# In-place means for the last groups, and mixing in idle banks between forward streams

### What does this kernel compute?

```python
y = jnp.fft.irfft2(u_f * k_f, s=(fft_size, fft_size))[..., :L, :L]
x = y + x * bias[:, None, None]
f1 = haar2d(x)
acc = jnp.zeros_like(f1[:, :conv_w.shape[1]])
for i in range(v.shape[0]):
    f3 = f1 * v[i]
    f4 = jnp.einsum('bchw,oc->bohw', f3, conv_w[i])
    f5 = jnp.sign(f4) * jax.nn.relu(jnp.abs(f4) - tau[i])
    acc = acc + f5
y = haar2d(acc, inverse=True)
return y + x
```

### What does the change do?

The mixing of groups 28 and 30 of each image writes banks 1 and 2 in place of 4 and 5. The upper and the lower edge exchange that come last (n = 1 and 3) leave out the last two groups of their half and are placed two steps earlier; the rows of the two groups left out are combined on partition 0 by three VectorE operations, `couple_upper` in step `end + 7` and `couple_near` in step `end + 39`. The turn of the lower half waits for `near_ready`.

```diff
--- before.py
+++ after.py
@@ -11,6 +11,7 @@
 EMB, ORDER = 33, 64
 UNITS = CH // 2
 ITEMS = P // 4
+NEAR = 2
 EDGE = P + 2
 NET = 2 * SIDE + 4 * ORDER + 4
 PAD = 2 * SIDE
@@ -64,6 +65,12 @@
 def spec_bank(k):
 
     return B_COEF if k >= N_ITEMS - ITEMS - 1 and k % 2 else B_SPEC
+
+
+def mix_banks(k):
+
+    b, j = divmod(k, 2 * ITEMS)
+    return B_ROWS if j in (ITEMS - 4, ITEMS - 2) else B_MIX
 
 
 def cols_bank(v):
@@ -116,7 +123,7 @@
     load_at, turn_at = {}, {}
     for b in range(BATCH):
         end = last_forward_step(b)
-        for n, last_item in enumerate((end - 11, end + 4, end + 22, end + 37)):
+        for n, last_item in enumerate((end - 11, end + 4 - NEAR, end + 22, end + 37 - NEAR)):
             load_at[last_item + 2] = (b, n)
             turn_at[last_item + 3] = (b, n)
     return load_at, turn_at
@@ -227,6 +234,9 @@
         edge_ready = sem("edge_ready")
         edge_back = sem("edge_back")
         side_step = sem("side_step")
+        upper_step = sem("upper_step")
+        near_step = sem("near_step")
+        near_ready = sem("near_ready")
         split_ready = sem("split_ready")
         turned_ready = sem("turned_ready")
         cols_psum = sem("cols_psum")
@@ -295,13 +305,15 @@
 
                 h, part = divmod(n, 2)
                 a = 2 + part * 2 * (ITEMS // 2)
-                e = 2 * ITEMS if part else a + 2 * (ITEMS // 2)
+                e = 2 * (ITEMS - NEAR) if part else a + 2 * (ITEMS // 2)
                 return coef[0:1, h, block, a:e, :, :].rearrange("p g c r -> p g (c r)"), e - a
 
             def load_edge(b, n):
                 h, part = divmod(n, 2)
-                sp.wait_ge(thresholded, b * 2 * ITEMS + (h * (ITEMS + 1) + (ITEMS // 2, ITEMS - 1)[part]))
+                sp.wait_ge(thresholded, b * 2 * ITEMS + (h * (ITEMS + 1) + (ITEMS // 2, ITEMS - 1 - NEAR)[part]))
                 after(sp, edge_back, 32 * (4 * b + n))
+                if n == 0:
+                    after(sp, near_ready, b)
                 if n == 1:
                     sp.wait_ge(coarse_ready, b + 1)
                 if n == 2:
@@ -382,6 +394,8 @@
                 pe.wait_ge(img_loaded[first], 16 * (img_nth[u] + 1))
                 pe.wait_ge(x_loaded[u % 2], 16 * (u // 2 + 1))
                 after(pe, rows_ready, u)
+                if u and u % (2 * UNITS) == 0:
+                    pe.wait_ge(scaled, u // (2 * UNITS) * 2 * ITEMS - ITEMS - 1)
                 near = toep_x[:, u % 2, :, SIDE - 1:P - 1:-1]
                 far = toep_x[:, u % 2, :, P - 1::-1]
                 for c in range(2):
@@ -432,9 +446,12 @@
                 last.then_inc(spec_psum, 1)
 
             def mix_channels(k):
-                v = ps[:, B_MIX:B_MIX + 2, :].rearrange("p g (i r b c) -> p g i r b c", i=PAR, r=2, b=NBLK)
+                v = ps[:, mix_banks(k):mix_banks(k) + 2, :].rearrange("p g (i r b c) -> p g i r b c", i=PAR, r=2, b=NBLK)
                 pe.wait_ge(spec_ready, k + 1)
-                after(pe, scaled, k)
+                after(pe, scaled, users(mix_banks, k))
+                if mix_banks(k) == B_ROWS:
+                    pe.wait_ge(rows_ready, (k // (2 * ITEMS) + 1) * 2 * UNITS)
+                    pe.wait_ge(conv_ready, (k // (2 * ITEMS) + 1) * 2 * UNITS)
                 for g in range(2):
                     for qb in range(NBLK):
                         for gp in range(2):
@@ -446,6 +463,8 @@
             def inv_cols(v):
                 pe.wait_ge(turned_ready, v + 1)
                 after(pe, cols_ready, users(cols_bank, v))
+                if v == LAST + 1:
+                    pe.wait_ge(scaled, (BATCH - 1) * 2 * ITEMS + ITEMS - 1)
                 for c in range(2):
                     for m in range(NBLK):
                         last = mm(ps[:, cols_bank(v), (c * NBLK + m) * P:(c * NBLK + m + 1) * P],
@@ -521,7 +540,7 @@
                 if h == 0:
                     act.wait_ge(split_ready, b + 1)
                 else:
-                    act.wait_ge(thresholded, (b + 1) * 2 * ITEMS)
+                    act.wait_ge(near_ready, b + 1)
                 act.wait_ge(edge_back, 32 * (4 * b + 2 * h + 2))
                 after(act, cols_psum, v - 1)
                 nc.scalar.copy(turned[:, v % 2, :, :, :].rearrange("p c b (g r) -> p c (b g) r", r=2),
@@ -598,7 +617,7 @@
                 after(dve, thresholded, k - 2)
                 _, h, q = item_place(k)
                 V.tensor_tensor(mixed[:, k % 3, :].rearrange("p (m g c) -> p g m c", g=2, c=CH),
-                                ps[:, B_MIX:B_MIX + 2, :].rearrange("p g (m c) -> p g m c", c=CH),
+                                ps[:, mix_banks(k):mix_banks(k) + 2, :].rearrange("p g (m c) -> p g m c", c=CH),
                                 v_sb[:, h * ITEMS + q, :].rearrange("p (g m) -> p g m", g=2).unsqueeze(3).to_broadcast([P, 2, 8, CH]),
                                 ALU.mult).then_inc(scaled, 1)
 
@@ -634,13 +653,32 @@
                 V.tensor_copy(coarse[0], pair_sum[:, :, :]).then_inc(ready, 1)
 
             def combine_edge(b, n):
-                rows_n = 2 * (ITEMS // 2 - n % 2)
+                rows_n = 2 * (ITEMS // 2 - n % 2 * (1 + NEAR))
                 dve.wait_ge(edge_loaded, 32 * (4 * b + n + 1))
                 V.tensor_tensor(edge[0:rows_n, 2, :], edge[0:rows_n, 0, :], edge[0:rows_n, 1, :], ALU.add)
                 V.tensor_tensor(edge[0:rows_n, 3, :], edge[0:rows_n, 0, :], edge[0:rows_n, 1, :], ALU.subtract
                                 ).then_inc(edge_ready, 1)
 
+            near = [coef[0:1, 1, m, 2 * (ITEMS - NEAR):2 * ITEMS, :, :].rearrange("p g c r -> p (g c r)") for m in range(NBLK)]
+            near_sum = edge[0:1, :, :].rearrange("p a n -> p (a n)")[:, 0:NEAR * 2 * 2 * CH]
+
+            def couple_near(b):
+
+                dve.wait_ge(thresholded, (b + 1) * 2 * ITEMS)
+                V.tensor_tensor(near_sum, near[0], near[1], ALU.add).then_inc(near_step, 1)
+                V.tensor_tensor(near[1], near[0], near[1], ALU.subtract).then_inc(near_step, 1)
+                dve.wait_ge(near_step, 2 * b + 2)
+                V.tensor_copy(near[0], near_sum).then_inc(near_ready, 1)
+
             side = [coef[0:1, :, m, 0:2, :, :].rearrange("p h g c r -> p h (g c r)") for m in range(NBLK)]
+            upper = [coef[0:1, 0, m, 2 * (ITEMS - NEAR):2 * ITEMS, :, :].rearrange("p g c r -> p (g c r)") for m in range(NBLK)]
+
+            def couple_upper(b):
+
+                V.tensor_tensor(near_sum, upper[0], upper[1], ALU.add).then_inc(upper_step, 1)
+                V.tensor_tensor(upper[1], upper[0], upper[1], ALU.subtract).then_inc(upper_step, 1)
+                dve.wait_ge(upper_step, 3 * b + 2)
+                V.tensor_copy(upper[0], near_sum).then_inc(upper_step, 1)
 
             def couple_sides(b):
 
@@ -662,8 +700,15 @@
                 if step + 1 in item_at:
                     scale(item_at[step + 1])
                 for b in range(BATCH):
+                    if step == last_forward_step(b) + 7:
+                        dve.wait_ge(edge_back, 32 * (4 * b + 2))
+                        dve.wait_ge(thresholded, b * 2 * ITEMS + ITEMS - 1)
+                        couple_upper(b)
+                    if step == last_forward_step(b) + 39:
+                        dve.wait_ge(edge_back, 32 * (4 * b + 4))
+                        couple_near(b)
                     if step == last_forward_step(b) + 8:
-                        dve.wait_ge(edge_back, 32 * (4 * b + 2))
+                        dve.wait_ge(upper_step, 3 * b + 3)
                         couple(b, lambda: dve.wait_ge(thresholded, b * 2 * ITEMS + ITEMS + 1), split_step, side_step)
                         couple_sides(b)
                 if step in edge_turn_at:
```

### Where does the old version spend its time?

The page is one execution under the profiler, slowest core; times in us unless marked ns, Lnnn a source line. Parts: engine busy times, 40 slices in busy tenths (PEclk is TensorE's granted clock), DMA queues, the critical chain, the costliest instruction groups (busy, mean ns, idle before and its releaser), DMA issues.

```text
span 1961.8 us, 45506 instructions
## 1 busy us (share of the span) xinstructions
PE 1828.5 (93%) x16912; PEld 1694.6 (86%) x16912; DVE 1494.9 (76%) x1886; ACT 1475.3 (75%) x2564; POOL 1259.7 (64%) x772
## 2 busy tenths in 40 slices
PE   5989998899989999899998999989998999988879
PEld 4889997799979999889987999879997999977767
DVE  3435668799966767899994677879996667789978
ACT  2666777788857777788885777878885777778866
POOL 1335888766745676876782666786664576687850
PEclk9999999999999999999999999999999999989989
DMA  6998775577777888567777888757777788824347
GB/s 191 278 267 235 223 223 152 155 219 221 233 245 235 246 257 247 158 199 230 216 227 241 247 249 258 217 153 229 216 227 256 226 256 246 252 98 157 120 139 244
DMA packets 291512, 426.18 MB, mean 217 GB/s; under 512 B 25888, under 2 KB 159584, under 8 KB 291296
## 3 DMA queue, kind: packets, MB, share of 16 engines
q1 hardware_dynamic: 291296, 423.27, 71.1%
HBM read 287.67 MB, written 134.48 MB: 215 GB/s over the span
## 4 chain that ended last, share of the span: by engine, by line
PE 70%; DVE 12%; issue 7%; DMA 7%; ACT 2%; SPq 1%; POOL 1%; DVEq 0%; ACTq 0%; POOLq 0%
PE ps L442 11%; PE ps L402 9%; PE ps L451 9%; PE ps L393 9%; PE ps L429 7%; PE ps L415 7%; PE ps L392 5%; PE ps L404 5%; PE ps L430 5%; PE ps L459 5%; DMA toep_y<-taps_dram 3%; DVE mixed L600 3%; DVE mixed L607 2%; DVE cols L616 2%; DVE conv L592 1%
## 5 line engine op out<-in xcount | busy, mean ns | idle before, releaser
L685 POOL TENSOR_TENSOR rest<-conv,parts 128x512 f32<-128x512 f32 x256 | 404.9, 1582 | 475.9 <-ACT parts L493 441.7
L692 POOL TENSOR_TENSOR mixed<-mixed,t_sb 128x1024 f32<-128x1024 f32 x256 | 524.4, 2048 | 156.3 <-ACT mixed L517 154.5
L607 DVE SCALAR_TENSOR_TENSOR mixed<-mixed,signs 128x1024 f32<-128x1024 f32 x256 | 424.2, 1657 | 4.0 <-POOL mixed L692 3.8
L592 DVE SCALAR_TENSOR_TENSOR conv<-img,bias_sb,ps 128x256 f32<-128x256 f32 x512 | 222.4, 475 | 194.4 <-PE ps L404 175.0
L393 PE MATMUL ps<-toep_x,img 128*128 128x128 f32 x2048 | 337.5, 277 | 9.2 <-DMA toep_x<-taps_dram 6.0
L699 POOL TENSOR_TENSOR coef<-mixed 128x512 f32<-128x512 f32 x256 | 341.9, 1335 | 3.5 <-DVE mixed L607 3.5
L442 PE MATMUL ps<-mix,spec 64*128 64x128 f32 x4096 | 303.6, 288 | 37.1 <-DVE mixed L600 31.2
L402 PE MATMUL ps<-toep_y,rows 128*128 128x256 f32 x1024 | 311.4, 386 | 19.9 <-DVE conv L592 13.8
L600 DVE TENSOR_TENSOR mixed<-ps,v_sb 128x1024 f32<-128x1024 f32 x256 | 310.3, 1212 | 7.8 <-PE ps L442 7.8
L442 PEld LDWEIGHTS ps<-mix,spec 64*128 64x128 f32 x4096 | 255.4, 191 | 69.1 <-issue 36.2
L451 PE MATMUL ps<-inv_half,turned 128*128 128x128 f32 x2048 | 279.1, 281 | 33.6 <-DVE cols L616 22.1
(11 more groups left out here) (48 smaller groups left out, 2845.3 us busy)
## 6 DMA issues: line engine op xcount, KB each, us to landing
toep_y<-taps_dram SPq DMA_DIRECT2D x256, 256.0 KB, 4.6
conv_dram<-conv SPq DMA_DIRECT2D x256, 256.0 KB, 5.2
img<-in_x SPq DMA_DIRECT2D x128, 512.0 KB, 5.5
done<-conv_dram SPq DMA_DIRECT2D x214, 256.0 KB, 5.0
out<-done SPq DMA_DIRECT2D x214, 256.0 KB, 4.8
img<-in_x SPq DMA_DIRECT2D x128, 256.0 KB, 4.2
toep_x<-taps_dram SPq DMA_DIRECT2D x128, 256.0 KB, 4.1
toep_x<-taps_dram SPq DMA_DIRECT2D x128, 128.0 KB, 3.7
```

The source lines that it names most:

```text
L607: V.scalar_tensor_tensor(mixed[:, k % 3, :], mixed[:, k % 3, :], 0.0, signs[:, k % 2, :], ALU.max, ALU.mult).then_inc(soft_ready, 1)
L685: G.tensor_tensor(rest[:, :], conv[:, u % 2, :, :].rearrange("p c w -> p (c w)"), parts[:, u % 2, 0, :], ALU.subtract).then_inc(rest_ready, 1)
L692: G.tensor_tensor(v, v, t_sb[:, h * ITEMS + q, :].unsqueeze(2).to_broadcast([P, 16, CH]), ALU.subtract).then_inc(diff_ready, 1)
```

### How fast was the old version?

| | |
|---|---|
| median of 3 runs | 1953.01 us (1951.02 to 1967.5) |
| profiled execution, its own time | 1963.61 us |
| its span | 1961.8 us |
| TensorE matmul busy | 1828.5 us, 93% |
| VectorE busy | 1494.9 us, 76% |
| ScalarE busy | 1475.3 us, 75% |
| GpSimd busy | 1259.7 us, 64% |
| chain that ended last | PE 70%, DVE 12%, issue 7%, DMA 7% |

### What happened to the run time?

The kernel now needs 0.65% less time.

| | before | after |
|---|---|---|
| median | 1958.39 us (7 runs) | 1946.03 us (7 runs) |
| ratio, 95% interval | | 0.9935 [0.9917, 0.9953] |
| profiled execution's own time | 1963.61 us | 1948.51 us |
| its span | 1961.8 us | 1946.7 us |
| VectorE busy | 1494.9 us | 1521.0 us |

The account below looks back on a forecast made before the run. Between forward streams VectorE was taken to set the pace, with the upper edge exchange in its queue. Gains of 17 + 5 + 1 = 23 us, less 3 us for the shifted stall, gave 1933 us, range 1917 to 1950 us.

Parts of the forecast that it names:

- the 23 us that were added up: Sum of the gains forecast: 17 us upper exchange, 5 us end of the last image, 1 us idle banks.
- The upper exchange, forecast 17 us: Gaps between forward streams: VectorE's waits of 3.75 and 2.4 us end for 1.8 us of operations; 5 us per first three images, 2 last.
- The lower exchange of the three inner images, forecast nothing: Inner lower exchanges: the 6.93 us wait remains, the 7.41 us behind it become VectorE's wait for the return; nothing counted.
- The rival that the prediction feared: VectorE waits for the lower return: each inner lower exchange costs 8 us more; with upper gain halved, about 1963 us.
- The last image, forecast 5 us at its end and 2 at its gap: ScalarE's 11.1 us wait for the return shrinks, about 5 us; the gap gives 2, its outward transfer costing no wait.
- The idle banks, forecast 1 us: Mixing in idle banks takes only part of TensorE's 31.2 us behind the scaling; VectorE and GpSimd pace the gaps: 1 us.
- The 3 us taken off: Deducted from the summed gain for what the shifted stall costs while groups are still being thresholded.

### Why was the prediction right in its direction and wrong in its reasons?

The forecast was 1933 us from 1953, 20 us faster, with a chance of 0.50 for a gain of over 1% and 0.42 for a change within 1%. Measured were 12.4 us (1958.39 to 1946.03, ratio 0.9935 [0.9917, 0.9953]), 0.65%, so the less likely of the two came true. Faster was right and the time lies in the range of 1917 to 1950 us, but by luck: 17 of the 23 us that were added up stood on a place that gave about 1 us, and 10.5 us came from a place counted as nothing.

**The main cause.** The gain comes from the lower edge exchange. With it changed alone the kernel took 1943.75 us, ratio 0.9917 [0.9891, 0.9942]; with the upper exchange changed alone the ratio was 1.0003, with the mixing banks alone 0.9994. And within the lower exchange it comes from which engine stands at the return transfer. Before, ScalarE's copy that turns the first lower unit's coefficients waited for it, 12.6 us in the second image, and held the casts behind it that VectorE and TensorE needed; TensorE stood 7.1 us. After, the exchange is back before that copy, VectorE is the one that waits for it (5.80 us), and TensorE stands twice, 2.0 and 3.0 us. Over the three inner images TensorE was not busy for 26.4 us of these stretches before and for 17.4 us after: 9.0 of the 10.5 us gained there. The slower clock behind such gaps (1.2 GHz for 23.9 us of the stretches before, for 10.2 us after) has a smaller part, since TensorE's busy time in them fell by 1.5 us only. When ScalarE was made to stand at the return again, with the exchange as early as in the change, the kernel took 1955.1 us, and the stretch of five units around the exchange went back to about 40 us: before the change 40.5, 38.2 and 40.6 us, with the whole change 36.5, 36.2 and 36.2, with the lower exchange changed alone 38.2, 36.3 and 35.0, with ScalarE held 40.4, 39.5 and 40.5. About 1 us of each of the last comes from one more held operation on VectorE and not from ScalarE itself.

**The upper exchange, forecast 17 us, gave about 1 us at most.** It was to start two steps earlier, ahead of the gap between two images' forward units, in return for three operations on one partition. The gaps' first two units took 51.9 us in sum before and 51.0 us after. The prediction saw rightly that VectorE's waits of 3.75 us and 2.4 us would end; they did. The step that failed was the price of what came in: "three operations on one partition, about 1.8 us together", taken from a place where GpSimd was idle. Beside GpSimd's work they took 2.37 + 1.75 + 0.41 = 4.5 us. With GpSimd's two operations of that step cut to a sixteenth of their columns the first two fell to 0.77 and 0.73 us, which shows the overlap to be the cause. Nor was the old wait worth its length: GpSimd had done its work inside it, and VectorE's next operations had run unheld. A copy and an add one step later, 0.23 and 0.68 us before, took 1.81 and 1.66 us. So 4.5 + 2.6 = 7.1 us came in where 5.9 us of waiting went (3.75 and 2.14 in the second image). With the three operations left out altogether, the next ones were held instead (1.97 us for an add that takes 0.27 us otherwise), and the gap became 2.2 to 2.3 us an image shorter than with them, not 4.5. The Trainium skill, page "SBUF — State Buffer", section "Who interferes with whom", states the rule: a VectorE instruction with two SBUF inputs contends with a GpSimd instruction that reads SBUF, and whoever comes first keeps the shared port for the whole instruction. The trace agrees: the held operations end 0.55 and 0.54 us after GpSimd's, and the scaling on VectorE, which has one of its inputs in PSUM, keeps its 1.21 us throughout. That the operations span a single partition did not keep them from being held.

**The lower exchange of the three inner images, forecast nothing, gave 10.5 us.** The prediction said that the outward wait would stay and that the wait behind it would become VectorE's own. Both happened (3.59 and 5.80 us in the second image, 7.27 and 7.39 before). The step that failed was to count a wait as the same whichever queue it stands in. The wait before was reckoned by VectorE's idle time, but VectorE stood behind ScalarE. ScalarE's 12.6 us were passed over; in the waits of the profile before they stand as idle time with no releaser named ("issue"):

```profile
ACT turned L527 <- issue: 39.3, 3, 13.7
```

The rival that the prediction feared, 8 us more for each inner exchange because VectorE now waits in its own queue, did not come: they got 2.1 to 4.3 us shorter.

**The last image, forecast 5 us at its end and 2 at its gap,** gave 2.0 us in all from its last forward unit to the end, where 7 stood. ScalarE's first lower turn of it started 16.2 us earlier (1889.56 against 1905.79), 13.1 of which had come from the images before; of the 3.1 us left, 1.1 were lost again behind it.

**The idle banks, forecast 1 us,** gave nothing measurable. With them changed alone TensorE's wait for the scaling fell from 31.2 to 22.2 us, and the kernel took 1958.98 us where it had taken 1959.88: that wait did not set the time, as the prediction had said of the gaps. **The 3 us taken off** stood for what the earlier exchange would cost while groups are still being thresholded. The three intervals in which it now stands sum to 88.2 us in both kernels, so no such loss shows.

### What carries over to other kernels?

When a transfer has to be waited for, ask what stands in the queue behind the wait, on each engine that could take it, and how long the busiest engine then stands: here TensorE stood 7.1 us with the wait on ScalarE, and 2.0 and 3.0 us with it on VectorE. Read every long idle row of the waiting engine, also one whose releaser is not named. Price a VectorE operation that is moved beside GpSimd's work by rows in which both engines run; here adds and subtractions with both inputs in SBUF, and a copy, lasted until GpSimd's operation was nearly done or just over, even on one partition. An idle stretch in which another engine does work that would otherwise conflict is worth less than its length.

### What did the runs show of the hardware?

A one-partition add of 512 elements took 0.68 us with GpSimd idle and 2.37 us beside it, and a copy of 128x128 elements 0.23 us and 1.81 us. Eight matmuls took 1.06 us at the full clock and 2.05 us at the lower one, which TensorE was granted for 6.8 us after it had stood for 3.5 us.

Unchanged stretches of the kernel vary by more than one would guess: the lower exchange took 38.2 to 41.5 us in nine passes of three kernels that leave it as before, so one trace alone could not have told a gain of 2 us there from chance. Part of it goes with TensorE's clock: the four passes with 10.2 us at the lower clock took 40.3 to 41.5 us, the five with 6.8 us took 38.2 to 40.5.
